# Plain fp32 for the first feature group and the router logits, and new engine orders, in a three-layer transformer kernel

## The chip, the cores and the metric

The kernel runs as one program on the 8 cores of one Trainium2 chip. Each core computes 128 rows of the result from its own inputs; no core talks to another. The metric is the device time of the slowest core in microseconds (us).

## The reference

x has shape (4, 256, 256). Three layers follow one another, each on a layer norm of x: x + 0.5 FFN, x + attention, x + 0.5 FFN (the same weights both times).

```python
# FFN: router, then 32 experts, all computed densely
probs = softmax(x @ gate.T); top 8 of 32; 4 of them may be moved to one of the first 4 by a similarity table
combine = sum(one_hot(indices) * weights)
for wgu, wd, cw in experts:            # 256 -> 2*96 -> 256
    g, u = split(x @ wgu.T);  y += (silu(g) * u) @ wd.T * cw
# attention: 16 heads of 16, one shared key and value, causal
out = softmax(mask(q @ k.T / 4)) @ v;  out @ Wo + bo
```

All of it is in fp32.

## The kernel before

A core owns one tile of 128 rows (OWN) and needs the other 128 rows of its sequence (OTHER) for keys and values. So the first FFN is computed for both tiles, the attention and the second FFN for OWN alone.

The 32 x 96 expert features are laid out as 6 groups of 512. A *unit* is one tile with one group; the first layer has 12 units, the last has 6 (12 to 17). `UNITS` sets their order: the groups below `PAIRED` alternate between the tiles, then OWN runs through the rest, then OTHER. A unit does this:

- `GU u a`, for the halves a = 0 and 1: TensorE multiplies x^T with 256 gate and 256 up columns into one of three banks `gu`; ScalarE takes silu (or a tanh form for units in `TANH_UNITS`) into `h`; VectorE multiplies by the up part. A bank is free when that is done (`hidden_done`).
- `CW u`: GpSimd multiplies `h` by the combine weights `cw` of the tile (L294), which the router steps R1a to R2g of VectorE give.
- `TR u`: TensorE transposes h into the one bank `tr`; ScalarE rounds it to `ht_hi`, VectorE takes the rest, `ht_lo`. A transpose waits for the rest of the unit before.
- `DN u`: the down product, added up in the bank `dn`.

Products of fp32 accuracy are made of fp32r ones (one pass of TensorE): both operands are split into a rounded part and a rest, and `split_product` (L741) adds hi·hi, hi·lo and lo·hi. x^T is split in `XT` (ScalarE `xt_hi`, VectorE `xt_lo`); the weights arrive in 18 chunks of 512 KB by SyncE's queue, two gate-and-up chunks and one down chunk a group. `W n` is ScalarE's rounded copy of chunk n in the order of `CHUNK_OF`, `WL n` the rest, on VectorE (L650) or GpSimd (L383). The second FFN reads the same split weights. `RL` is the router's product with the gate, which is split too (`GW`).

Each engine walks its own list of steps, written out by hand: `PE_STEPS`, `ACT_STEPS`, `DVE_STEPS`, `POOL_STEPS`. Semaphores carry every dependence, so a list's order decides only who waits. `FL n` in TensorE's list is a run of `FILLS[n]` filler products of bf16, 128x512, whose result nobody reads; those of the first layer write `dn`. The rest of the steps belong to the norm (LN), the attention (QV, KT, QT, SC scores, PT transposed probabilities, PV, AT, OW) and the running sum (XA).

## Time and profile before

| | |
|---|---|
| three runs, median | 136.86 us (136.75 to 137.12) |
| profiled execution, whole | 137.02 us |
| its span, slowest core | 135.2 us (134.6 to 135.2 over the cores) |
| TensorE busy | 122.5 us, 91% |
| VectorE busy | 81.8 us, 60% |
| ScalarE busy | 68.2 us, 50% |
| GpSimd busy | 53.8 us, 40% |
| DMA | 10.84 MB, nearly all before 40 us |

The span runs from the first to the last instruction of a core; some 1.8 us of the measured time lie outside it. PE is TensorE, PEld its weight loads, DVE VectorE, ACT ScalarE, POOL GpSimd, SP SyncE. Durations of single products contain their latency; how fast TensorE works is read from the distance of their starts. The stages can be told by what TensorE writes: the first layer up to 79.8 us, the attention up to 103.5, the last layer up to 132.7.

### The profile page before, as it was taken

The numbers are of one execution on the slowest core, as the hardware profiler recorded it, in microseconds if no ns is written. First come the engines' busy times: TensorE is split into PE (matmuls) and PEld (weight loads), VectorE is DVE, ScalarE is ACT, GpSimd is POOL, SyncE is SP. The second block draws the span as 40 slices with busy tenths as digits, with TensorE's granted clock in tenths as the row PEclk, the third lists the DMA queues.
The fourth block names the chain that finished last, engine by engine and source line by source line (L and its number), as shares of the span: only waits on it lengthen the run. The fifth ranks groups of instructions, "written<-read, shape, count | busy, mean of one in ns | idle before, by whom it ended". The sixth has DMA issues, their size and how long they took to land.

```text
span 135.2 us, 2439 instructions; the slowest of 8 cores (134.6 to 135.2 us)
## 1 busy us (share of the span) xinstructions
PE 122.5 (91%) x882; PEld 99.2 (73%) x882; DVE 81.8 (60%) x190; ACT 68.2 (50%) x142; POOL 53.8 (40%) x70
## 2 busy tenths in 40 slices
PE   0399888999899999999999899999986999999992
PEld 0238565856799989898898787778735788888991
DVE  0645899899998637636622555386643788333331
ACT  3137795385686186341351997699311832443310
POOL 4331008529994994494130325163101000913300
DMA  5799999999810000000000000000000000000001
GB/s 86 161 336 306 308 343 281 286 379 357 220 66 0 0 5 2 0 0 0 7 0 0 0 0 5 0 0 5 5 0 0 0 2 0 0 7 0 0 0 39
DMA packets 3948, 10.84 MB, mean 80 GB/s; under 512 B 864, under 2 KB 1376, under 8 KB 3936
## 3 DMA queue, kind: packets, MB, share of 16 engines
q1 hardware_dynamic: 3936, 10.69, 26.1%
q8 instruction: 7, 0.11, 0.4%
q14 instruction: 5, 0.04, 0.1%
HBM read 10.55 MB, written 0.13 MB: 79 GB/s over the span
## 4 chain that ended last, share of the span: by engine, by line
PE 76%; DVE 13%; ACT 4%; issue 3%; DMA 2%; POOL 0%; DVEq 0%
PE gu L730 30%; PE dn L730 25%; PE job L730 9%; PE tr L823 6%; DVE w_lo L650 5%; PE job L887 3%; DMA x<-x_in 2%; PE job L770 1%; DVE h L664 1%; ACT L497 1%; ACT L468 1%; DVE cw L646 1%; ACT probs L497 1%; DVE stats L546 1%; PE job L865 1%
## 5 line engine op out<-in xcount | busy, mean ns | idle before, releaser
L294 POOL TENSOR_TENSOR h<-h,cw 128x512 f32<-128x512 f32 x18 | 23.6, 1327 | 33.4 <-DVE h L664 16.6
L730 PE MATMUL gu<-w_hi,xt_hi 128*128 128x512 f32 x72 | 30.2, 420 | 2.4 <-DVE h L664 2.3
L730 PE MATMUL gu<-w_lo,xt_hi 128*128 128x512 f32 x72 | 28.3, 393 | 0.0
L670 DVE TENSOR_TENSOR ht_lo<-tr,ht_hi 128x512 fp32r<-128x512 f32 x18 | 12.4, 690 | 20.0 <-ACT ht_hi L422 20.0
L730 PE MATMUL gu<-w_hi,xt_lo 128*128 128x512 f32 x72 | 22.5, 393 | 0.0
L422 ACT ACTIVATE ht_hi<-tr 128x512 fp32r<-128x512 f32 x18 | 10.8, 599 | 21.1 <-PE tr L823 21.1
L650 DVE TENSOR_TENSOR w_lo<-raw,w_hi 128x1024 fp32r<-128x1024 f32 x13 | 18.7, 1448 | 2.4 <-ACT w_hi L422 2.4
L422 ACT ACTIVATE w_hi<-raw 128x1024 fp32r<-128x1024 f32 x18 | 18.5, 1058 | 0.9 <-DMA raw<-weights 0.9
L730 PE MATMUL dn<-w_hi,ht_hi 128*128 128x256 f32 x72 | 18.8, 296 | 0.0
L730 PEld LDWEIGHTS gu<-w_hi,xt_hi 128*128 128x128 f32 x72 | 13.7, 190 | 5.9 <-DVE w_lo L650 1.9
L730 PE MATMUL dn<-w_lo,ht_hi 128*128 128x256 f32 x72 | 17.7, 278 | 0.0
L383 POOL TENSOR_TENSOR w_lo<-raw,w_hi 128x1024 fp32r<-128x1024 f32 x5 | 13.1, 2632 | 7.4 <-ACT w_hi L422 7.4
L730 PEld LDWEIGHTS gu<-w_hi,xt_lo 128*128 128x128 f32 x72 | 13.5, 188 | 3.1
L730 PEld LDWEIGHTS gu<-w_lo,xt_hi 128*128 128x128 f32 x72 | 13.7, 191 | 2.1
L730 PEld LDWEIGHTS dn<-w_lo,ht_hi 128*128 128x128 f32 x72 | 13.6, 189 | 0.1
L730 PEld LDWEIGHTS dn<-w_hi,ht_hi 128*128 128x128 f32 x72 | 13.5, 188 | 0.2
L730 PE MATMUL dn<-ident_b 128*128 128x512 bf16 x43 | 13.0, 445 | 0.0
L468 ACT ACTIVATE h<-gu 128x256 f32<-128x256 f32 x20 | 7.5, 385 | 7.9 <-PE gu L730 7.8
L730 PE MATMUL dn<-w_hi,ht_lo 128*128 128x256 f32 x72 | 11.4, 280 | 0.0
L823 PE MATMUL tr<-ident,h 128*128 128x128 f32 x72 | 10.9, 274 | 0.3
L468 ACT ACTIVATE h<-gu,rstd 128x256 f32<-128x256 f32 x12 | 5.7, 474 | 8.7 <-PE gu L730 8.7
L823 PEld LDWEIGHTS tr<-ident,h 128*128 128x128 f32 x72 | 8.5, 140 | 2.1 <-issue 0.6
(149 smaller groups left out, 184.8 us busy)
## 6 DMA issues: line engine op xcount, KB each, us to landing
raw<-weights SPq DMA_DIRECT2D x18, 512.0 KB, 14.4
raw_qvk<-qvk_w SPq DMA_DIRECT2D x1, 400.0 KB, 15.1
x<-x_in SPq DMA_DIRECT2D x2, 128.0 KB, 2.7
wo_sb<-wo SPq DMA_DIRECT2D x1, 256.0 KB, 15.7
bo_sb<-bo SPq DMA_DIRECT2D x1, 128.0 KB, 15.7
out_x<-x SPq DMA_DIRECT2D x1, 128.0 KB, 1.7
sim_bd<-sim SPq DMA_DIRECT2D x4, 4.0 KB, 6.6
gate_raw<-gate_t SPq DMA_DIRECT2D x1, 32.0 KB, 6.0
```

What stands on the lines that cost most here:

```text
L294: V.tensor_tensor(mine, mine, cw[:, t, :, None].to_broadcast([P, E, EF]), ALU.mult).then_inc(weighed, 1)
L383: V.tensor_tensor(w_lo[:, c, :], raw[:, c, :], w_hi[:, c, :].bitcast(f32), ALU.subtract)\
L422: return nc.scalar.activation(out_, in_, ACT.Copy, scale=scale)
L468: nc.scalar.activation(mine, gates, ACT.Silu, scale=rstd[:, t:t + 1] if late else 1.0).then_inc(gate_done, 1)
L497: ins = nc.scalar.activation(probs[:, c % 2, a, :], job_bank(step)[:, a * P:(a + 1) * P], ACT.Exp, bias=neg_max[:, t, HB * c + a:HB * c + ...
L546: link(V.bn_stats(stats[:, t, :], x[:, t, :]))
L646: V.tensor_reduce(cw[:, 0:nt, :], prod8.rearrange("p i k e -> p i e k"), AX, ALU.add).then_inc(cw_ready, 1)
L650: V.tensor_tensor(w_lo[:, c, :], raw[:, c, :], w_hi[:, c, :].bitcast(f32), ALU.subtract)\
L670: V.tensor_tensor(ht_lo[:, n % 2, :], tr_bank[:, 0:FC * P], ht_hi[:, n % 2, :].bitcast(f32), ALU.subtract).then_inc(ht_ready, 1)
L730: return nc.tensor.matmul(out_, lhs, rhs, start=start, stop=stop, **kw)
L823: ins = nc.tensor.transpose(tr_bank[:, j * P:(j + 1) * P], h[:, n % HR, j * P:(j + 1) * P], ident[:])
L887: ins = nc.tensor.transpose(dst[:, a * P:(a + 1) * P], probs[:, c % 2, a, :], ident[:])
```

## The change

- `NATIVE` = 1: for group 0 of the first layer the GU products are plain fp32, `raw` weights with a whole copy of x^T, `xt`. ScalarE makes it in a new step `XF`, ahead of XT, for norms 0, 1 and 4. Group 0's gate-and-up chunks are still split, for the last layer, but last of all (`SPLITS`), and their splits wait until the fp32 products have read x (`read_by_native`, since the rest and the raw weights may share memory).
- The router's logits are plain fp32 with the raw gate; the split of the gate goes.
- `PAIRED` is 3, `HR` (slots of h) 8, other units use tanh.
- `split_product` does all hi·hi terms first and waits for each rest where it is first used; GU takes x's rest before the weights' rest.
- The order of landing (`LOADS`) and of splitting are apart; loads 4 and 5 change places.
- All four lists and the filler counts are new.

```diff
@@ -27,7 +27,7 @@
 CHUNK = KC * HC
-HR = 6
+HR = 8
 GU_BANKS = 3
@@ -41,7 +41,8 @@
-PAIRED = 2
+PAIRED = 3
+NATIVE = 1
 UNITS = [(t, g) for g in range(PAIRED) for t in (OWN, OTHER)] + [(t, g) for t in (OWN, OTHER) for g in range(PAIRED, G)]
@@ -50,6 +51,7 @@
+WHOLE = (0, 1, 4)
@@ -69,35 +71,35 @@
 PE_STEPS = steps("""
-    XT 0, FL 0, XT 1, GU 0 0, RL 0, GU 0 1, GU 1 0, GU 1 1, R2a 0, GU 2 0, R2b 0 1, R2b 0 0, GU 2 1, GU 3 0, GU 3 1, GU 4 0,
-    FL 1, FL 2, GU 4 1, FL 3, TR 0, GU 5 0, GU 5 1, TR 1, DN 0, GU 6 0, TR 2, DN 1, GU 6 1, DN 2, TR 3, GU 7 0, DN 3, TR 4,
-    GU 7 1, GU 8 0, TR 5, DN 4, DN 5, TR 6, GU 8 1, GU 9 0, TR 7, GU 9 1, DN 6, TR 8, DN 7, GU 10 0, TR 9, GU 10 1, XT 2,
-    GU 11 0, QV 0, KT 0, GU 11 1, QT 1, QT 0, DN 8, DN 9, SC 0 0, TR 10, SC 0 1, DN 10, TR 11, PT 0 0, DN 11, PT 0 1, SC 0 2,
...
+    XT 0, FL 0, XT 1, GU 0 0, RL 0, GU 0 1, GU 1 0, R2a 0, R2b 0 1, R2b 0 0, FL 1, GU 1 1, GU 2 0, GU 2 1, GU 3 0, FL 2, GU 3 1,
+    GU 4 0, FL 3, GU 4 1, GU 5 0, TR 0, GU 5 1, TR 1, DN 0, DN 1, TR 2, GU 6 0, GU 6 1, TR 3, DN 2, DN 3, GU 7 0, TR 4, GU 7 1,
+    GU 8 0, TR 5, DN 4, GU 8 1, GU 9 0, TR 6, GU 9 1, DN 5, TR 7, DN 6, GU 10 0, TR 8, DN 7, DN 8, GU 10 1, GU 11 0, XT 2, TR 9,
+    QV 0, KT 0, GU 11 1, QT 1, QT 0, TR 10, SC 0 0, DN 9, SC 0 1, TR 11, DN 10, PT 0 0, DN 11, PT 0 1, SC 0 2, SC 0 3, PV 0 0,
+    FL 4, PV 0 1, XT 3, PT 0 2, KT 1, QV 1, FL 6, PT 0 3, SC 1 0, SC 1 1, FL 7, SC 1 2, PV 0 2, PT 1 0, SC 1 3, PV 0 3, PT 1 1,
+    PT 1 2, FL 10, PV 1 0, PV 1 1, PT 1 3, FL 12, PV 1 2, PV 1 3, AT 0, FL 13, AT 1, OW 0, OW 1, FL 16, XT 4, RL 1, FL 17,
+    GU 12 0, GU 12 1, GU 13 0, R2a 1, GU 13 1, R2b 1 0, GU 14 0, GU 14 1, GU 15 0, GU 15 1, GU 16 0, GU 16 1, TR 12, GU 17 0,
+    TR 13, DN 12, TR 14, DN 13, GU 17 1, TR 15, DN 14, TR 16, DN 15, TR 17, DN 16, DN 17""")
 ACT_STEPS = steps("""
-    XT 0, GW, W 0, W 1, XT 1, W 2, RL 0, GU 0 0, GU 0 1, W 3, W 4, GU 1 0, GU 1 1, R2a 0, W 5, W 6, GU 2 0, GU 2 1, GU 3 0,
-    GU 3 1, W 7, GU 4 0, W 8, W 9, TR 0, GU 4 1, W 10, GU 5 0, W 11, TR 1, W 12, W 13, GU 5 1, TR 2, W 14, W 15, GU 6 0, GU 6 1,
-    TR 3, TR 4, GU 7 0, GU 7 1, W 16, WQ, TR 5, W 17, GU 8 0, TR 6, GU 8 1, TR 7, GU 9 0, GU 9 1, TR 8, GU 10 0, GU 10 1, XT 2,
...
+    XF 0, XT 0, XF 1, XT 1, W 0, RL 0, GU 0 0, R2a 0, W 1, GU 0 1, GU 1 0, GU 1 1, W 2, GU 2 0, W 3, GU 2 1, GU 3 0, GU 3 1, W 4,
+    W 5, W 6, GU 4 0, W 7, GU 4 1, TR 0, W 8, TR 1, GU 5 0, GU 5 1, W 9, W 10, TR 2, GU 6 0, TR 3, GU 6 1, W 11, W 12, GU 7 0,
+    W 13, TR 4, WQ, GU 7 1, GU 8 0, TR 5, W 14, GU 8 1, W 15, TR 6, GU 9 0, GU 9 1, W 16, TR 7, W 17, TR 8, XT 2, GU 10 0,
+    GU 10 1, QV 0, GU 11 0, TR 9, KT 0, QT 1, QT 0, GU 11 1, TR 10, SC 0 0, TR 11, SC 0 1, PT 0 0, PT 0 1, SC 0 2, SC 0 3, XT 3,
+    PT 0 2, KT 1, PT 0 3, SC 1 0, SC 1 1, PT 1 0, SC 1 2, PT 1 1, CM 0, SC 1 3, PT 1 2, CM 1, PT 1 3, AT 0, AT 1, XF 4, XT 4,
+    GU 12 0, GU 12 1, RL 1, R2a 1, GU 13 0, GU 13 1, GU 14 0, GU 14 1, GU 15 0, GU 15 1, GU 16 0, TR 12, TR 13, TR 14, GU 16 1,
+    GU 17 0, TR 15, GU 17 1, TR 16, TR 17""")
 DVE_STEPS = steps("""
-    LNa 0, LNe 0, LNb 0, LNa 1, LNe 1, XT 0, LNb 1, WL 0, XT 1, WL 1, RL 0, R1a 0, R1b 0, WL 2, R1c 0, R1d 0, GU 0 0, GU 0 1,
-    R1e 0, R1f 0, WL 3, WL 4, GU 1 0, R2b 0 0, R2x 0 0, GU 1 1, R2b 0 1, GU 2 0, GU 2 1, R2x 0 1, GU 3 0, R2c 0, R2d 0, R2e 0,
...
+    LNa 0, LNe 0, LNb 0, LNa 1, LNe 1, LNb 1, XT 0, XT 1, RL 0, R1a 0, R1b 0, R1c 0, R1d 0, R1e 0, R1f 0, GU 0 0, WL 0, GU 0 1,
+    R2b 0 0, R2x 0 0, GU 1 0, R2b 0 1, GU 1 1, R2x 0 1, GU 2 0, GU 2 1, R2c 0, WL 3, R2d 0, R2e 0, GU 3 0, WL 4, R2f 0, R2g 0,
+    GU 3 1, GU 4 0, WL 6, GU 4 1, TR 0, WL 7, TR 1, WL 8, GU 5 0, GU 5 1, TR 2, GU 6 0, WL 9, TR 3, WL 10, WL 11, GU 6 1, GU 7 0,
+    TR 4, WL 13, GU 7 1, TR 5, GU 8 0, GU 8 1, TR 6, WL 14, TR 7, WL 16, GU 9 0, GU 9 1, TR 8, XA 0, LNa 2, LNe 2, LNb 2, XT 2,
+    GU 10 0, GU 10 1, QV 0, GU 11 0, KT 0, TR 9, GU 11 1, SC 0 0, TR 10, SC 0 1, TR 11, XA 1, LNa 3, SC 0 2, LNe 3, SC 0 3,
+    LNb 3, PV 0, XT 3, KT 1, QV 1, SC 1 0, SC 1 1, SC 1 2, SC 1 3, PV 1, PT 1 0, PT 1 1, PT 1 2, PT 1 3, NO 0, NO 1, WL 17, OW,
+    LNa 4, LNb 4, XT 4, RL 1, LNe 4, R1a 1, R1b 1, R1c 1, GU 12 0, R1d 1, GU 12 1, R1e 1, R1f 1, R2b 1 0, GU 13 0, GU 13 1,
+    R2x 1 0, R2c 1, GU 14 0, GU 14 1, R2d 1, R2e 1, GU 15 0, R2f 1, R2g 1, GU 15 1, TR 12, GU 16 0, TR 13, TR 14, GU 16 1,
+    GU 17 0, TR 15, GU 17 1, TR 16, TR 17, XA 2""")
 POOL_STEPS = steps("""
-    LNp 0, LNp 1, ATC, GW, CONST, WL 5, WL 6, CW 0, CW 1, CW 2, CW 3, WL 7, PADS, CW 4, CW 5, WL 10, WL 13, CW 6, CW 7, CW 8, WQ,
...
+    LNp 0, ATC, LNp 1, CONST, WL 1, WL 2, CW 0, CW 1, CW 2, CW 3, CW 4, WL 5, PADS, CW 5, WL 12, CW 6, WQ, CW 7, WL 15, CW 8,
+    CW 9, LNp 2, CW 10, CW 11, QV 0, PT 0 0, PT 0 1, LNp 3, PT 0 2, QV 1, CS 0, PT 0 3, CS 1, CM 0, XA 0, CM 1, LNp 4, CW 12,
     CW 13, CW 14, CW 15, CW 16, CW 17""")
@@ -121,14 +123,17 @@
-TANH_UNITS = [6, 10]
-FILLS = {0: 11, 1: 2, 2: 10, 3: 0, 4: 5, 6: 3, 7: 4, 10: 2, 12: 4, 13: 2, 16: 6, 17: 0}
+TANH_UNITS = [7, 10, 12, 17]
+FILLS = {0: 6, 1: 0, 2: 0, 3: 7, 4: 5, 6: 0, 7: 6, 10: 0, 12: 2, 13: 3, 16: 5, 17: 0}
-LOADS = [(0, 0), (0, 1), (1, 0), (1, 1), (0, 2), (2, 0), (2, 1), (1, 2), (3, 0), (3, 1), (2, 2), (4, 0), (4, 1), (3, 2), (5, 0), (5, 1), (4, 2), (5, 2)]
-CHUNK_OF = [PARTS * g + p for g, p in LOADS]
+LOADS = [(0, 0), (0, 1), (1, 0), (1, 1), (2, 0), (0, 2), (2, 1), (1, 2), (3, 0), (3, 1), (2, 2), (4, 0), (4, 1), (3, 2), (5, 0), (5, 1), (4, 2), (5, 2)]
+LANDING = {PARTS * g + p: n for n, (g, p) in enumerate(LOADS)}
+SPLITS = [(1, 0), (1, 1), (2, 0), (0, 2), (2, 1), (1, 2), (3, 0), (3, 1), (2, 2), (4, 0), (4, 1), (3, 2), (5, 0), (5, 1), (4, 2), (5, 2)]
+SPLITS += [(0, 0), (0, 1)]
+CHUNK_OF = [PARTS * g + p for g, p in SPLITS]
@@ -152,6 +157,7 @@
+        xt = sb("xt", [P, 2, KC, P], f32)
...
@@ -264,6 +269,16 @@
+        def native(u):
+
+            return u < FIRST and UNITS[u][1] < NATIVE
+
+        def read_by_native(eng, c):
+
+            g, a = divmod(c, PARTS)
+            if g < NATIVE and a < 2:
+                eng.wait_ge(gu_done, 2 * UNITS.index((OTHER, g)) + a + 1)
         @block.sync
-                sp.dma_start(raw[:, CHUNK_OF[n], :], weights[CHUNK_OF[n]]).then_inc(raw_loaded[n], 16)
+                g, part = LOADS[n]
+                sp.dma_start(raw[:, PARTS * g + part, :], weights[PARTS * g + part]).then_inc(raw_loaded[n], 16)
@@ -374,12 +390,10 @@
-                elif name == "GW":
-                    pool.wait_ge(gate_hi_ready, 1)
-                    V.tensor_tensor(gate[:, :, 1, :], gate_raw[:], gate[:, :, 0, :].bitcast(f32), ALU.subtract).then_inc(gate_ready, 1)
...
+                    read_by_native(pool, c)
                     V.tensor_tensor(w_lo[:, c, :], raw[:, c, :], w_hi[:, c, :].bitcast(f32), ALU.subtract)\
                         .then_inc(w_by_pool, 1)
@@ -423,15 +437,15 @@
-                if name == "GW":
-                    act.wait_ge(gate_loaded, 16)
-                    copy(gate[:, :, 0, :], gate_raw[:]).then_inc(gate_hi_ready, 1)
-                elif name == "W":
-                    act.wait_ge(raw_loaded[n], 16)
+                if name == "W":
+                    act.wait_ge(raw_loaded[LANDING[CHUNK_OF[n]]], 16)
                     copy(w_hi[:, CHUNK_OF[n], :], raw[:, CHUNK_OF[n], :]).then_inc(w_hi_ready, 1)
...
+                elif name == "XF":
+                    filled(act, ("XT", n))
+                    copy(xt[:, NORM_TILE[n]].rearrange("p k n -> p (k n)"), job_bank(("XT", n))[:, 0:C]).then_inc(xt_ready, 1)
@@ -562,14 +576,15 @@
+                    if n in WHOLE:
+                        dve.wait_ge(xt_ready, WHOLE.index(n) + 1)
...
-                    parts = job_bank(step)[:, 0:nt * 2 * E].rearrange("p (i s e) -> p i e s", i=nt, s=2)
-                    V.tensor_reduce(logits[:, 0:nt, 0:E], parts, AX, ALU.add).then_inc(drained_sem(step), 1)
+                    V.tensor_copy(logits[:, 0:nt, 0:E], job_bank(step)[:, 0:nt * E].rearrange("p (i e) -> p i e", i=nt)).then_inc(drained_sem(step), 1)
@@ -738,14 +754,18 @@
-            def split_product(out_, terms, wait_lo=None, start=True, **kw):
-
-                parts = [(a_hi, b) for a_hi, _, b_hi, b_lo in terms for b in (b_hi, b_lo)]
-                parts += [(a_lo, b_hi) for _, a_lo, b_hi, _ in terms]
-                for m, (lhs, rhs) in enumerate(parts):
-                    if wait_lo and m == 2 * len(terms):
-                        wait_lo()
-                    ins = mm(out_, lhs, rhs, start and m == 0, m == len(parts) - 1, **kw)
+            def split_product(out_, terms, wait_lo=None, start=True, wait_b_lo=None, a_lo_first=False, **kw):
+
+                hi = [(a_hi, b_hi) for a_hi, _, b_hi, _ in terms]
+                with_b_lo = ([(a_hi, b_lo) for a_hi, _, _, b_lo in terms], wait_b_lo)
+                with_a_lo = ([(a_lo, b_hi) for _, a_lo, b_hi, _ in terms], wait_lo)
+                m = 0
+                for parts, ready in [(hi, None)] + ([with_a_lo, with_b_lo] if a_lo_first else [with_b_lo, with_a_lo]):
+                    if ready:
+                        ready()
+                    for lhs, rhs in parts:
+                        ins = mm(out_, lhs, rhs, start and m == 0, m == 3 * len(terms) - 1, **kw)
+                        m += 1
                 return ins
@@ -772,20 +792,11 @@
                     dst = claim(step)
                     norms = ROUTER_NORMS[n]
-                    for m in norms:
-                        hi_ready(pe, ("XT", m))
-                    if n == 0:
-                        pe.wait_ge(gate_ready, 1)
-                    nt = len(norms)
-                    both = [gate[:, k].rearrange("p s e -> p (s e)") for k in range(KC)]
-                    for i in range(nt):
+                    pe.wait_ge(gate_loaded, 16)
+                    for i, m in enumerate(norms):
+                        pe.wait_ge(xt_ready, WHOLE.index(m) + 1)
                         for k in range(KC):
-                            mm(dst[:, i * 2 * E:(i + 1) * 2 * E], xt_hi[:, i, k], both[k], i == k == 0, False, skip_group_check=True)
-                    for m in norms:
-                        drained(pe, ("XT", m))
-                    for i in range(nt):
-                        for k in range(KC):
-                            ins = mm(dst[:, i * 2 * E:(i + 1) * 2 * E], xt_lo[:, i, k], both[k], False, k == KC - 1, skip_group_check=True)
+                            ins = mm(dst[:, i * E:(i + 1) * E], xt[:, i, k], gate_raw[:, k, :], i == k == 0, k == KC - 1, skip_group_check=True)
                     ins.then_inc(job_filled, 1)
@@ -804,16 +815,29 @@
-                    if u < FIRST:
-                        load_split(pe, LOAD_OF[PARTS * g + a])
+                    chunk = PARTS * g + a
+                    split = LOAD_OF[chunk]
                     if i >= GU_BANKS:
                         pe.wait_ge(hidden_done, i - GU_BANKS + 1)
-                    first_of_norm = a == 0 and u in (0, 1, FIRST)
-                    if first_of_norm:
-                        hi_ready(pe, ("XT", norm_of(u)))
+                    if native(u):
+                        pe.wait_ge(raw_loaded[LANDING[chunk]], 16)
+                        pe.wait_ge(xt_ready, WHOLE.index(norm_of(u)) + 1)
+                        for k in range(KC):
+                            ins = mm(gu_banks[i % GU_BANKS][:, 0:HC], xt[:, t, k], raw[:, chunk, k * HC:(k + 1) * HC], k == 0, k == KC - 1)
+                        ins.then_inc(gu_done, 1)
+                        continue
+                    pe.wait_ge(w_hi_ready, split + 1)
+                    hi_ready(pe, ("XT", norm_of(u)))
+
+                    def low_x_ready():
+                        drained(pe, ("XT", norm_of(u)))
+
+                    def low_w_ready():
+                        load_split(pe, split)
+
                     ins = split_product(gu_banks[i % GU_BANKS][:, 0:HC],
                                         [(xt_hi[:, t, k], xt_lo[:, t, k], gu_w(w_hi, g, a, k), gu_w(w_lo, g, a, k)) for k in range(KC)],
-                                        wait_lo=(lambda: drained(pe, ("XT", norm_of(u)))) if first_of_norm else None)
+                                        wait_lo=low_x_ready, wait_b_lo=low_w_ready, a_lo_first=True)
                     ins.then_inc(gu_done, 1)
@@ -825,8 +849,14 @@
+                    split = LOAD_OF[PARTS * g + 2]
                     if n < FIRST:
-                        load_split(pe, LOAD_OF[PARTS * g + 2])
+                        pe.wait_ge(w_hi_ready, split + 1)
+
+                    def low_w_ready():
+                        if n < FIRST:
+                            load_split(pe, split)
+
...
                                           dn_w(w_hi, g, j), dn_w(w_lo, g, j)) for j in range(FC)],
-                                        wait_lo=lambda: pe.wait_ge(ht_ready, n + 1), start=n in (0, FIRST), skip_group_check=True)
+                                        wait_lo=lambda: pe.wait_ge(ht_ready, n + 1), wait_b_lo=low_w_ready, start=n in (0, FIRST), skip_group_check=True)
```

## Rows read from the trace of the kernel before

**Rows 1.** The page's busy tenths in 40 slices of the span, TensorE and VectorE.

```profile
PE   0399888999899999999999899999986999999992
DVE  0645899899998637636622555386643788333331
```

**Rows 2.** Busy time by stretch: length, each engine's busy microseconds (instructions), granted clock, DMA.

```profile
10.80:35.70 24.90, 22.53 (x104) 16.53 (x104) 22.28 (x53) 16.54 (x28) 11.41 (x8) 1.00 0.98 320
35.70:79.80 44.10, 43.72 (x299) 39.37 (x298) 25.75 (x45) 23.43 (x48) 24.16 (x20) 1.00 0.05 12
79.80:103.50 23.70, 22.03 (x300) 16.28 (x297) 14.09 (x35) 13.93 (x42) 7.17 (x13) 1.00 0.01 2
103.50:132.70 29.20, 28.82 (x173) 24.65 (x172) 15.35 (x48) 10.85 (x21) 7.17 (x9) 1.00 0.00 1
```

**Rows 3.** The chain of waits in time: start, length, what.

```profile
18.79 2.27 DVE w_lo L650 x2
...
29.80 3.96 DVE w_lo L650 x2
```

**Rows 4.** Timeline of TensorE at the start: start, length, instruction, idle before.

```profile
5.89 4.90 PE L730 MATMUL dn<-ident_b 128*128 128x512 bf16 x11
...
10.88 0.68 PE L730 MATMUL gu<-w_hi,xt_hi 128*128 128x512 f32 x1
...
17.33 0.47 PE L730 MATMUL gu<-w_hi,xt_hi 128*128 128x512 f32 x1 [0.95 <-DVE h L664]
...
27.48 2.76 PE L730 MATMUL dn<-ident_b 128*128 128x512 bf16 x12
...
34.24 0.47 PE L730 MATMUL gu<-w_hi,xt_hi 128*128 128x512 f32 x1 [0.76 <-DVE h L664]
```

**Rows 5.** The chain again: two halves of the gate-and-up product, twelve instructions.

```profile
53.92 2.77 PE gu L730 x12
```

**Rows 6.** The fp32 output product of attention: its second weight loads, the fillers behind.

```profile
99.44 0.30 PEld L730 LDWEIGHTS dn<-wo_sb,attn_t 128*128 128x128 f32 x2 [0.27 <-ACT attn_t L422]
...
99.98 1.46 PE L730 MATMUL tr<-ident_b 128*128 128x512 bf16 x6
```

**Rows 7.** Timeline of ScalarE at the start.

```profile
8.24 1.04 ACT L422 ACTIVATE w_hi<-raw 128x1024 fp32r<-128x1024 f32 x1
10.16 1.06 ACT L422 ACTIVATE w_hi<-raw 128x1024 fp32r<-128x1024 f32 x1 [0.88 <-DMA raw<-weights]
...
15.05 1.28 ACT L468 ACT_TABLE_LOAD   x1
```

**Rows 8.** The first fillers on core 2, its timeline of TensorE.

```profile
5.25 3.71 PE L730 MATMUL dn<-ident_b 128*128 128x512 bf16 x11
```

**Rows 9.** Timeline of VectorE: the first logits, and h of GU 4 0.

```profile
13.56 0.29 DVE L572 TENSOR_REDUCE logits<-job 128x64 f32<-128x128 f32 x1 [0.33 <-PE job L730]
...
33.69 0.41 DVE L664 SCALAR_TENSOR_TENSOR h<-h,gu 128x256 f32<-128x256 f32 x1
```

**Rows 10.** Splits by engine (minimum/median/maximum ns), and GpSimd's scalings beside and without them.

```profile
L650 DVE TENSOR_TENSOR w_lo<-raw,w_hi x13: 1204/1219/2230, 9.3 to 56.1; 128x1024 fp32r<-128x1024 f32 x13
L383 POOL TENSOR_TENSOR w_lo<-raw,w_hi x5: 2389/2423/3392, 20.7 to 47.1; 128x1024 fp32r<-128x1024 f32 x5
...
29.62 6.08 POOL L294 TENSOR_TENSOR h<-h,cw 128x512 f32<-128x512 f32 x4 [3.95 <-DVE cw L646]
...
114.75 4.12 POOL L294 TENSOR_TENSOR h<-h,cw 128x512 f32<-128x512 f32 x4 [9.62 <-DVE cw L646]
```

**Rows 11.** The hand-off to the last layer: ScalarE, then TensorE.

```profile
102.34 0.38 ACT L422 ACTIVATE xt_hi<-job 128x256 fp32r<-128x256 f32 x1 [2.95 <-PE job L770]
...
102.87 0.38 PE L730 MATMUL job<-gate,xt_hi 128*128 128x64 f32 x2 [0.56 <-ACT xt_hi L422]
...
103.48 0.48 PE L730 MATMUL gu<-w_hi,xt_hi 128*128 128x512 f32 x1
```

**Rows 12.** The chain at the end: the transpose of unit 15.

```profile
124.92 0.63 PE tr L823 x4
```

20 lines of the change are left out of this document (2 added, 18 removed).

## The prediction

> **What bounds the kernel now.** I read the busy shares by slice first. TensorE shows 8 and 9 from slice 3 to the end, with a dip only near 100 us, while VectorE shows 8 and 9 from about 13 to 40 us and 3 to 6 later [rows 1]. So two engines could set the pace early and one alone later. The table by stage says the same in microseconds [rows 2]: from 10.8 to 35.7 us VectorE is busy 22.28 of 24.90 and TensorE 22.53, and that still counts filler products; from 35.7 to 79.8 us TensorE has 43.72 of 44.10; in the attention stage up to 103.5 us it has 22.03 of 23.70; in the last expert layer 28.82 of 29.20. A gain must come from the first stretch, or from less TensorE work later.
>
> The chain of waits says which waits they are. In the stretch up to 35.7 us it leaves TensorE for VectorE again and again, longest in two weight splits of 2.27 us and two of 3.96 us [rows 3]. TensorE's own timeline shows the price [rows 4]: its first expert product starts at 10.88; it idles 0.95 us at 17.33 and 0.76 us at 34.24 for an h of VectorE, and it burns 12 fillers (27.48 to 29.90). The sixth unit's second half begins at 34.24 and, at 1.385 us a half (12 products in 2.77, [rows 5]), ends at 35.63. I take this point, twelve halves and one unit transposed, as the mark M.
>
> From 10.88 to M are 24.75 us. Needed in them: 12 x 1.385 = 16.6, TR 0 4 x 0.11, router products about 1.5 (estimate: eight small ones and six for the flip and the similarity, at 0.11 each): 18.5. The 0.11 is the distance of two weight loads, two of 0.19 in 0.30 [rows 6]. The other 6.2 are waits and fillers.
>
> **The change, part by part.**
>
> *Native first group.* Four halves (GU 0 and 1) become two fp32 products of 512 columns each instead of six products. The nearest row is the attention output, fp32 of 256 columns: one such product is two instructions; its second pair of weight loads starts at 99.44, the first product can start when a load is in (some 0.11 later), and the fillers behind it begin at 99.98 [rows 6]. That is 0.43 for 256 columns, 0.86 for 512, 1.71 for a half: +0.33 each, +1.3 us for four. Lower end: if width cost nothing, 0.86 a half, -2.1 for four. Upper end: the 1.2 GHz level, 3.42 a half, +8.1. I take +1.3, plus the cold part below.
>
> *The start.* FL 0 has 6 fillers, not 11. Eleven took 4.90 us here, from 5.89 [rows 4], so one is 0.427 us: 512 columns at the 1.2 GHz level, though the granted clock of rows 2 reads 1.00. Six end at 8.45, XT 1 then takes about 0.45, and GU 0 0 starts at 8.9. Its other inputs are there: the copy of chunk 0 started at 8.24, so that chunk had landed, and chunk 1 had at 10.16 [rows 7]. Before, chunk 0 had also to be rounded and its rest taken. TensorE begins 2.0 us earlier. On this core the products come at full rate only from about 11.1 (the first one of GU 0 0 takes 0.68, [rows 4]). GU 0 0 so does 2.1 us of work at half rate and ends at 11.7. Bounds: on core 2 the 11 fillers took only 3.71 [rows 8], so there the clock rose some 2 us earlier and the cold loss (1.05) nearly vanishes.
>
> *Router logits.* Four (then two) fp32 products of 32 columns are eight (four) instructions at 0.115, 0.9 us, as the eight of before; the gate's two small splits go. VectorE copies instead of adding pairs. Taken as 0; logits reach VectorE at 12.7 instead of 13.56 [rows 9].
>
> *Splits moved, three paired groups.* This is the large term. Between the logits at 13.56 and the end of GU 4 0's h at 34.10 [rows 9] VectorE is all but full: 20.5 us. It holds both router parts, nine halves of h and five weight splits: three at 1.22 and the two of 3.96, 7.6 together. After the change the same span of its list holds the same router steps and halves, but only WL 0, 3 and 4: group 0 needs no split, and units 4 and 5 share group 2. Three at 1.22 are 3.7, and none has GpSimd's scaling beside it, since that waits for the combine weights. Saved 3.9. Against it I put 0.6 idle: ScalarE loads its table (1.28, [rows 7]), copies R2a and W 1, and so gives GU 0 1's gate at 18.1. So h of GU 4 0 is done at 12.7 + 20.5 - 3.9 + 0.6 = 29.9, against 34.10.
>
> TensorE in the same time: RL 11.7 to 12.6; GU 0 1 to 14.4; GU 1 0 to 16.1; R2a and R2b to 17.3 with 0.6 idle for ScalarE's copy; GU 1 1 to 19.0; GU 2 0, 2 1, 3 0, 3 1 and 4 0 to 26.0 (five of 1.385, banks free in time); FL 3's seven to 27.5; GU 4 1 to 28.9; GU 5 0 waits for h of GU 3 1 (29.55) and ends at 31.0; TR 0 to 31.45; GU 5 1 to 32.85. GpSimd's two splits (2.42 each at the median, [rows 10]) start when ScalarE's copies of 17.8 and 20.5 are in, done by 22.9; GU 4 0 needs the second at 25. So M is at 32.85 instead of 35.63: **-2.8 us**. VectorE alone would give -4.1.
>
> *Behind M.* WL 6, 7 and 8 meet GpSimd's first five scalings. Alone a split is 1.2 and with GpSimd up to 2.23; four scalings take 4.12 alone and 6.08 beside the splits [rows 10]. With 2.0 each, WL 8 ends at about 37.0, and h of GU 5 0 (37.4) is in just before GU 6 1 asks at 38.0; WL 5, behind CW 4 on GpSimd, ends at 39.9 to 40.9 and DN 2 asks at 40.3. I allow +0.3 for this and later small stalls to 79.8 us, bound 0 to 1.2 (one more split late).
>
> The Trainium skill (SBUF — State Buffer, "SBUF: two separate sides") says that GpSimd and a VectorE instruction with two SBUF inputs exclude each other for a whole instruction. Rows 10 agree: 3.96 for two splits of 1.22. By that rule alone each collision costs the loser a whole instruction of the other, which the 2.0 already holds; were it a fair division instead, the sum would be 0.3 better.
>
> *HR 8.* Two more slots: no ScalarE wait on a transpose stands in the chain before, so 0; it costs 4 KB more a partition.
>
> *Attention.* FL 4 to 13 have 16 fillers instead of 20, 0.216 each. Where TensorE set the pace 4 fewer would give -0.9; but they stand in gaps of the softmax's path (probabilities, copies, subtractions), and XT 3 comes behind the same five fillers and two PV. QV 1 takes the place of FL 6's three. I take 0, bounds -0.9 and +0.9.
>
> *Hand-off to the last layer.* XF 4 takes the place of XT 4's copy at 102.34, XT 4 follows to 103.1 [rows 11]. RL needs only XF 4: 102.87 + 0.46 = 103.33, where the expert products now wait until 103.48 and effectively 103.55. -0.2. WL 17 sits in VectorE's 1.5 us gap before the output sum: 1.22 ends 0.3 before it is asked. Bound: with a split of 2.23, +0.7.
>
> *Last layer.* Unit 12 in tanh form moves ScalarE's table load from 105.4 to about 108, behind two gates; h of GU 13 0 comes at 110.5, and GU 14 1 asks at 110.6. Combine weights come about 1.5 us later than now, but TR 12 stands one half (1.385) later. 0, bounds 0 and +0.7. At the end three TR wait for the split of the one before (unit 15's four take 0.63 there, [rows 12], against 4 x 0.11); the new list has three such places too. 0.
>
> **Sum.** -2.8 + 0.3 - 0.2 = -2.7. The profiled execution has span 135.2 and 137.02 us in all; its 1.8 outside the span stay. 137.02 lies 0.16 over the median of 136.86, so -2.7 gives 134.2 by the median (134.3 by that run).
>
> **Rivals.**
> A. *Half the gain.* A wait I didn't see takes the place of one removed: ScalarE, which must run W 4, 5 and 6 (3.2 us) ahead of GU 4 0's gate. For it: with my 28.4 for that gate, 0.8 us later copies reach VectorE's line directly. Against it: chunks aren't late; at 320 GB/s [rows 2] one lands each 1.64 us, the ninth near 22, and W 6 reads it at 27. One more stall of a half, 1.385: 135.6.
> B. *Slower: the clock.* Fillers are what TensorE now does while it is cold. If the change's six, a transpose and fp32 products don't lift it to 2.4 GHz as eleven did, four native halves at 3.42 take 13.7 instead of 7.9 (6.8 + 1.05), less what the gaps of 1.2 us in between hide: +4.5. M at 37.3, 1.7 later than before: 138.6. Each microsecond at 1.2 GHz costs 0.5, so it decides from some 5.4 us more of it, a rise after 16.5. For it: all 11 fillers of this core were cold. Against: core 2 rose within them [rows 8], and TensorE stays without a gap from 5.4 on. The Trainium skill (TensorE: Matmul & The Clock Gate, "What's actually happening") has the low clock as the default which activity releases; an fp32 product is activity, so by that rule 134.2 stands.
> C. *Given back.* TensorE reaches attention 2.5 us earlier, and WL 17 (contended, +0.7), the gates of the last layer (+0.7) and the attention bound (+0.9) all fall badly: 136.5 to 136.9. For it: these places are planned to within 0.3 us. Against: three at once.
>
> **Numbers.** Forecast 0.62, A 0.20, B 0.10, C 0.08. The forecast's own range is 133.0 to 135.2. With A and the nearer part of C, and the lower ends (earlier clock -1.0, attention -0.9), 132.5 to 136.5. What a measurement here can tell from no change is about 0.3%, 0.4 us. Faster: forecast, A and little of C: 0.83. Same: most of C: 0.05. Slower: B and a rest: 0.12.
>
> **What would show it.** GU 0 0 starts near 8.9 and a warm native half takes 1.7. M near 32.9. Two splits of 2 us no longer in the chain. TensorE over 98% busy from M to the end of DN 11, near 77.2 us; the attention stage 23.5 long, the last layer 29.2. Wrong would be: a half of 0.9 or 3.4 (native price, clock), M later than 34.2 (A), GU 0 0's start unmoved, or a stage behind M longer than now by over 0.7 (C).

## The result: faster by 1 per cent, half of what was predicted

The changed kernel takes 135.56 us (median of 135.06, 135.54, 135.57 and 136.33), the kernel before 137.09 (nine executions). The ratio is 0.9895, with an interval of 0.9863 to 0.9927: 1.5 us less by the medians, 1.4 by the ratio, where 2.7 were predicted and the range ended at 135.2. Twelve of seventeen executions of the changed kernel (five of nine here, seven of eight in e17), and some of several kernels below, took 146 to 151 us with a granted clock of 0.81 to 0.83 on one to three pairs of cores; the kernel before had none like them, what brings them on was not found, and the comparisons of times leave them out, while the traces of e15 and e17 are of such executions, each with two disturbed cores.

The profiled execution took 135.54 us with a span of 133.7 (before 137.02 and 135.2). Its busy tenths in 40 slices, the columns of [rows 1]:

```profile
PE   0399899989999999999998999999888999999992
...
DVE  0522978998969691774475454456864878155531
...
PEclk9999999999999999999999999999999999999999
```

Core 6, which the rows of before are from, by stage, with the columns of [rows 2]:

```profile
8.61:32.86 24.25, 23.18 (x94) 14.96 (x94) 18.85 (x50) 15.50 (x26) 9.31 (x7) 1.00 1.01 333
32.86:77.28 44.42, 43.94 (x297) 39.12 (x296) 28.37 (x48) 26.85 (x52) 25.35 (x20) 1.00 0.09 19
77.28:100.84 23.56, 21.64 (x294) 15.63 (x292) 14.57 (x36) 13.98 (x42) 7.58 (x14) 1.00 0.01 1
100.84:130.56 29.72, 29.37 (x173) 24.64 (x172) 16.83 (x52) 10.71 (x21) 7.17 (x9) 1.00 0.01 2
```

The first line begins with GU 0 0, the second with DN 0, the third behind DN 11, the fourth with GU 12 0, up to DN 17's end. Read the VectorE column (the third): 18.85 us where it was 22.28 on the same stretch [rows 2]. Its load went down and the stretch got shorter. Then read the lengths: behind DN 0 TensorE is as full as it was, and two of the three stages are longer. That is where the gain went.

I read the same four marks from the timeline of each of the eight cores. The table gives medians in us; the stages behind DN 0 agree within 0.1 us between cores (but for e14, where three cores need 49.8 us in the third), so 0.1 is a difference here. The start of DN 0 scatters more between the cores, by 0.8 us in the kernel before and 2.1 us in e5.

| kernel | GU 0 0 starts | DN 0 starts | to DN 11's end | to GU 12 0 | to DN 17's end | time |
|---|---|---|---|---|---|---|
| before | 10.33 | 35.42 | 43.78 | 23.67 | 29.16 | 137.09 |
| changed | 8.59 | 32.84 | 44.39 | 23.55 | 29.71 | 135.56 |
| e17_changed_again | 8.53 | 32.71 | 44.40 | 23.55 | 29.72 | 135.90 |
| e5_reorder_alone | 9.84 | 33.00 | 44.37 | 23.56 | 30.09 | 136.30 |
| e12_native_alone_2 | 8.55 | 34.31 | 44.62 | 23.55 | 29.31 | 136.89 |
| e14_third_pair_2 | 10.87 | 34.29 | 48.21 | 23.67 | 29.16 | 141.62 |
| e16_tr10_first_b | 8.65 | 32.52 | 43.62 | 23.60 | 29.32 | 134.45 |

Before to changed: -2.58 up to DN 0, +0.61, -0.12, +0.55; the sum is -1.54. The time column is from several sets of executions, each with the kernel before beside it: 137.09 for the changed kernel, 137.06 for e5, 137.21 for e12, 137.64 for e14, 136.92 for e16 and e17.

The chain of waits of the changed kernel on core 6 (start, length, what):

```profile
5.83 2.56 PE dn L746 x6
8.39 0.43 PE job L790 x2
8.81 2.38 PE gu L746 x4
11.20 0.81 PE job L746 x8
12.01 3.52 PE gu L746 x8
...
25.51 1.23 DVE w_lo L666
...
33.11 1.90 PE dn L746 x16
```

It runs through the six fillers into XT 1 and GU 0 0, which takes 2.38 us, partly at half rate. The two native halves behind it take 3.52, 1.76 each. The two splits of 3.96 and the two of 2.27 [rows 3] are gone; one split of 1.23 is left.

### The profile page after: what moved, and what is told of

Its sections match the earlier page's. It is cut to its first block, busy times and chain, and to the rows that moved or that the text cites. A ratio compares the mean times of both kernels' runs of the same rounds, so it can differ in the third digit from the quotient of the medians.

```text
span 133.7 us, 2415 instructions; the slowest of 8 cores (132.2 to 133.7 us)
## 1 busy us (share of the span) xinstructions
PE 121.7 (91%) x859; PEld 96.2 (72%) x859; DVE 81.5 (61%) x194; ACT 69.0 (52%) x144; POOL 53.1 (40%) x69
## 4 chain that ended last, share of the span: by engine, by line
PE 85%; DVE 5%; ACT 3%; issue 2%; DMA 2%; POOL 0%; DVEq 0%
PE gu L746 39%; PE dn L746 24%; PE job L746 10%; PE tr L847 6%; PE job L917 3%; DMA x<-x_in 2%; PE job L790 2%; DVE w_lo L666 1%; DVE cw L661 1%; ACT qs L436 1%; ACT w_hi L436 1%; DVE stats L560 1%; DVE p_lo L720 1%; DVE prod L659 0%; ACT p_hi L436 0%
## 5 line engine op out<-in xcount | busy, mean ns | idle before, releaser
L746 PE MATMUL gu<-w_hi,xt_hi 128*128 128x512 f32 x64 | 21.5, 417 | 0.5 <-DVE h L680 0.5
L746 PE MATMUL gu<-w_lo,xt_hi 128*128 128x512 f32 x64 | 20.1, 395 | 0.0
L746 PE MATMUL gu<-w_hi,xt_lo 128*128 128x512 f32 x64 | 20.0, 393 | 0.0
L746 PEld LDWEIGHTS gu<-w_hi,xt_hi 128*128 128x128 f32 x64 | 10.9, 189 | 3.1 <-DVE h L680 1.4
L746 PE MATMUL dn<-w_hi,ht_hi 128*128 128x256 f32 x72 | 12.6, 297 | 0.0
L746 PE MATMUL dn<-w_lo,ht_hi 128*128 128x256 f32 x72 | 11.5, 281 | 0.0
L680 DVE SCALAR_TENSOR_TENSOR h<-h,gu 128x256 f32<-128x256 f32 x20 | 8.0, 413 | 4.3 <-ACT h L482 4.2
L746 PEld LDWEIGHTS dn<-w_hi,ht_hi 128*128 128x128 f32 x72 | 9.8, 189 | 0.2
L746 PEld LDWEIGHTS dn<-w_hi,ht_lo 128*128 128x128 f32 x72 | 9.8, 189 | 0.0
L746 PEld LDWEIGHTS dn<-w_lo,ht_hi 128*128 128x128 f32 x72 | 9.8, 189 | 0.0
```

Of the source, the lines that this page charges most:

```text
L680: ins = V.scalar_tensor_tensor(mine, mine, rstd[:, t:t + 1] if norm_of(u) in CENTRED else 1.0, up, ALU.mult, ALU.mult)
L746: return nc.tensor.matmul(out_, lhs, rhs, start=start, stop=stop, **kw)
```

## Experiments

**What makes the gain up to DN 0.** First the new lists without fp32 expert products.

```
-NATIVE = 1
+NATIVE = 0                       # W, WL of group 0 early again
-FILLS = {0: 6, ...}
+FILLS = {0: 11, ...}
```

> The changed kernel with NATIVE = 0: group 0 is rounded and split again and multiplied in three parts, its two splits early as before (ScalarE's copies behind XT 0, VectorE's behind XT 0 and XT 1), and FL 0 has 11 fillers; the new order of the lists, three paired groups, eight slots of h and the fp32 router stay. Theory (the gain at the start is mostly the work that group 0 no longer needs, on TensorE's start and on VectorE, and the rest is order): GU 0 0 starts at 10.3 as in the kernel before, DN 0 at 34.5 to 35.4 instead of 32.8 (median of the cores); the total 136.8 to 137.5. Rival (the new order and the third pair give the gain by themselves): DN 0 at or before 33.5, total under 136.

Measured: DN 0 at 33.00, total 136.3 (0.993 of before, 0.990 to 0.996). My theory fell; the rival has DN 0 right and its total, under 136, wrong. With group 0 split and multiplied in three parts DN 0 comes 0.16 us later than with the fp32 products, no more. VectorE's timeline on core 6 shows why the two splits cost nothing there: they stand where it has nothing else to do (the bracket is the idle time before).

```profile
8.44 1.23 DVE L666 TENSOR_TENSOR w_lo<-raw,w_hi 128x1024 fp32r<-128x1024 f32 x1 [1.23 <-ACT w_hi L436]
11.45 0.42 DVE L582 TENSOR_TENSOR xt_lo<-job,xt_hi 128x256 fp32r<-128x256 f32 x1 [1.78 <-ACT xt_hi L436]
11.79 1.22 DVE L666 TENSOR_TENSOR w_lo<-raw,w_hi 128x1024 fp32r<-128x1024 f32 x1
```

GU 0 0 starts 1.25 us later (9.84 against 8.59), but the stretch from there to DN 0 is 23.00 instead of 24.32, since a split half takes 1.385 and a native one 1.76. The start itself scatters: e10 and e18 below have the same steps up to it and begin at 10.11 and 10.27. The total is higher than DN 0 says because this run's last layer is 0.38 longer than the changed kernel's, 30.09: TensorE waits ahead of GU 14 0 for an h that stands behind VectorE's R2x 1, 0.36 later here. I did not find why.

The other half of the pair: the lists of before, with fp32 products for group 0 (the fp32 router logits and the new product order stay).

```
-    ... GW, W 0, W 1, XT 1 ...   (ScalarE)   -    ... WL 0, XT 1, WL 1 ...  (VectorE)
+    XF 0, XT 0, XF 1, XT 1 ...               +    ... XT 1 ... TR 8, WL 16, XA 0 ... NO 1, WL 17
+    ... TR 8, W 16, W 17                     +FILLS[0] = 6, PAIRED = 2, HR = 6
```

> The kernel before in its own order (two paired groups, six slots of h, its own lists and fillers), but with group 0's gate and up products and the router logits in plain fp32, the two splits of group 0 put late (ScalarE's behind TR 8, VectorE's behind TR 8 and NO 1), and six fillers in FL 0. Theory (the end of the last layer and the stretch from DN 0 to DN 11 lost 0.55 and 0.61 us by their new lists alone): DN 0 at 33.0 to 34.0, from there to DN 11's end 43.8 as in the kernel before, the last layer 29.2, total 134.6 to 135.6, that is the same as the changed kernel or better. Rival (without the third pair and the new lists the freed time isn't used): DN 0 stays at 35, the total at 136.5 to 137.

Measured: DN 0 at 34.47, but 44.78 behind it; 136.96 and 137.28. Inconclusive, because my own edit got in the way: WL 16 sat between TR 8 and the layer norm, and TensorE waited for XT 2.

```profile
60.06 1.23 DVE L666 TENSOR_TENSOR w_lo<-raw,w_hi 128x1024 fp32r<-128x1024 f32 x1 [0.25 <-ACT w_hi L436]
...
63.78 0.41 PE L790 MATMUL job<-ident,xn 128*128 128x128 f32 x2 [0.69 <-DVE xn L575]
```

> e6_native_alone with the split WL 16 on VectorE right behind WL 15 (and ScalarE's copy W 16 behind TR 6), no longer between TR 8 and the layer norm that XT 2 waits for. Theory (the 0.85 us that TensorE waited for XT 2 there were that split): the stretch from DN 0 to DN 11's end falls from 44.77 to 43.9 to 44.0, and the total to 0.9 below e6_native_alone, some 136.2. Rival (TensorE arrives there earlier than the layer norm can be ready in any order): the wait stays at 0.5 or more.

Measured: 44.62, where 43.9 to 44.0 was expected: the wait ahead of XT 2 goes, and one of 0.7 us appears ahead of a transpose at 58.69. The total is 136.89, 0.9976 of before (0.9956 to 0.9996).

```profile
54.39 3.23 DVE L666 TENSOR_TENSOR w_lo<-raw,w_hi 128x1024 fp32r<-128x1024 f32 x2
...
58.69 0.63 PE L847 MATMUL tr<-ident,h 128*128 128x128 f32 x4 [0.53 <-DVE ht_lo L686]
```

This wait is again one of my edit: WL 16, now right behind WL 15, holds VectorE for 3.23 us, and what hands the bank of the transposes back comes late. So in the old lists the fp32 products bring DN 0 forward by 1.1 us, 0.84 of it is lost behind, and 0.3 us is what this placing of the late splits leaves. What a better one would leave no run shows.

Then the third pair alone, on the kernel before. The first attempt moved six splits:

```
-PAIRED = 2
+PAIRED = 3
-    ... GU 3 1, WL 8, WL 9, GU 4 0, TR 0, GU 4 1, GU 5 0, WL 11, TR 1, WL 12, TR 2, WL 14, GU 5 1, WL 15 ...
+    ... GU 3 1, GU 4 0, TR 0, GU 4 1, GU 5 0, WL 8, TR 1, WL 9, TR 2, WL 11, GU 5 1, WL 12, TR 3, WL 14 ...
```

> The kernel before with group 2 paired too (PAIRED = 3), no native product: its own lists and fillers, but VectorE's splits WL 8 and 9, which no unit now needs before unit 6, stand behind GU 5 0 and TR 1 instead of ahead of GU 4 0 (WL 11, 12, 14 and 15 one place later, ScalarE's W 8 and 9 behind GU 4 1), and DN 8, now the last product of the own tile, ahead of GU 10 0. Theory (the large term of the gain up to the mark is that two splits of some 3.96 us no longer stand between the logits and GU 4 0's h): DN 0 at 33.0 to 34.0 us (median of the cores) instead of 35.42, the total 135.5 to 136.5 as far as the later stretches hold. Rival 1 (the slack comes from all the lists together, or from the fp32 products): DN 0 at 35 or later. Rival 2 (the third pair is paid for at the start of attention, where one product fewer is left to cover it): DN 0 earlier, but the stretch from DN 0 to DN 11's end 0.3 to 1.0 us longer than 43.78.

Measured: DN 0 at 34.39, between the theory's bound and rival 1's, and 49.20 behind it, five times what rival 2 allowed; 141.45. TensorE waited there for the splits that I had put later, so this run does not tell the pair's own effect. The second attempt moved two and cut the fillers:

```
+    ... GU 3 1, GU 4 0, TR 0, GU 4 1, WL 8, GU 5 0, WL 9, WL 11, TR 1 ...     FILLS {1: 0, 2: 7, 3: 0}
```

> The kernel before with the third pair and only two splits moved: VectorE's WL 8 behind GU 4 1 and WL 9 behind GU 5 0, ScalarE's W 8 and 9 behind TR 0, the other splits where they were, DN 8 ahead of GU 10 0, and 7 fillers ahead of GU 4 1 instead of 12 (FL 1 and 2). Theory (the two splits of 3.96 us ahead of GU 4 0's h are the large term): DN 0 at 33.5 to 34.2 us instead of 35.42, and the stretch behind it 0.5 to 1.5 us longer than 43.78, since GU 6 0 waits for the splits that now come late in lists made for two pairs. Rival (the order of all the lists is what counts, the third pair alone is nothing): DN 0 at 35.0 or later.

Measured: DN 0 at 34.29. GU 0 0 started 0.54 later than in the kernel before (the gate weights' landing is ahead of it in the chain); counted from that start, DN 0 comes after 23.41 us instead of 25.05. So the two splits moved, with the third pair and five fillers fewer, are worth 1.6 of the 2.05 that everything new in e5 gives (25.05 to 23.00). The fillers are part of it: e9 moved the same two and more, kept all twelve, and needs 23.98. The chain on core 7 shows where they went:

```profile
31.98 1.90 ACT w_hi L422 x2
33.88 0.28 ACT h L468
34.18 0.42 DVE h L664
34.60 2.46 DVE w_lo L650
37.06 0.33 DVE h L664
37.40 2.81 DVE w_lo L650 x2
40.20 0.61 DVE ht_lo L670
```

The same splits, beside GpSimd's scalings, now stand ahead of GU 6 0 and TR 2, and the stretch is 4.4 us longer, not the 0.5 to 1.5 I expected. The pair moves the due time of two splits by one unit. The new lists also run DN 0 and DN 1 ahead of GU 6 0; I take it that this makes the later due time a gain, but no run has it alone.

**Fewer fillers at the start.** FL 0 from 6 to 3.

> The changed kernel with 3 fillers in FL 0 instead of 6. Theory (the start is a serial chain: x landing, XT 0, the fillers, XT 1, GU 0 0): GU 0 0 starts up to 1.28 us earlier (3 x 0.427), at 7.7 or when its chunk has landed, its products at half rate, so DN 0 0 to 0.7 us earlier and the total with it. Rival (the fillers are what lifts the clock, so the rise comes later by as much as they are cut): GU 0 0 takes longer by what it starts earlier, DN 0 unmoved or up to 1 us later.

Measured: GU 0 0 starts at 7.76 (0.83 earlier) and DN 0 at 32.85, unmoved in the median of the cores. The rival held there, but the slowest core sets the time: one execution took 135.66, the other three 137.93 to 138.78, and in each of the three one or two cores have spans of 136.1 to 136.9 at a granted clock of 1.00, where the others have 134.5 at most. So with three fillers fewer three of four executions are 2.4 to 3.2 us above the changed kernel's 135.56. Core 7 shows how:

```profile
8.63 3.78 PE L746 MATMUL gu<-raw,xt 128*128 128x512 f32 x4 [0.94 <-DMA raw<-weights]
12.20 1.75 PE L746 MATMUL job<-gate_raw,xt 128*128 128x32 f32 x8
13.77 5.50 PE L746 MATMUL gu<-raw,xt 128*128 128x512 f32 x8
```

Two native halves take 5.50 us, where the timeline of a core at full rate has 3.68, and eight router instructions 1.75, not 0.97. The core works at half rate, the 1.2 GHz level, until about 19.9 us, behind 0.94 us of idle ahead of GU 0 0. Core 2 did the same; they reach DN 0 at 36.62 and 36.13, 3.8 and 3.3 us behind the median, not far from the 4.5 of the prediction's rival B.

**Behind DN 0.** Four tries at the +0.61. The first is the product order.

```
-for parts, ready in [(hi, None)] + [with_a_lo, with_b_lo] ...
+parts = [(a_hi, b) for ... for b in (b_hi, b_lo)] + [(a_lo, b_hi) ...]
```

> The changed kernel with the product order of the kernel before: high times high and high times low in turns, then low times high, and the weights' low parts waited for ahead of the first product. Theory (the stretch behind the mark M is 0.7 to 1.0 us longer because of the gap at 69.5 and single late inputs, not because of the order): the DN products stay at 1.42 to 1.44 and the GU halves at 1.385 to 1.40, the total is 0 to +0.8 us against the changed kernel (a low part is now waited for two products earlier, in places). Rival (the new order costs, since each product of low x or low weights now reloads what an alternating one kept): DN falls to 1.41, the stretch to the end of DN 11 is 0.4 us shorter, the total -0.4.

Measured: 44.53 (+0.14) behind DN 0, 29.60 (-0.11) in the last layer; 136.03 and 136.84. The DN products fall from 17.82 to 17.61 us over twelve of them, the GU halves rise from 17.01 to 17.34 (starts to next starts, summed). Each theory had one half right; the sum is +0.03.

The gap ahead of SC 0 0 in the changed kernel:

```profile
68.96 0.63 PE L847 MATMUL tr<-ident,h 128*128 128x128 f32 x4
69.98 0.38 PE L746 MATMUL job<-ident_b,hide 128*128 128x512 bf16 x1 [0.40 <-ACT qs L436]
```

```
-    QT 1, QT 0, TR 10, SC 0 0, DN 9, SC 0 1, TR 11
+    QT 1, QT 0, DN 9, TR 10, SC 0 0, SC 0 1, TR 11
```

> The changed kernel with DN 9 moved ahead of TR 10 on TensorE, so that one product more stands between QT and SC 0 0. Theory (the gap of about 1.0 us at 69.1 to 70.5 is ScalarE's two copies of q, 0.46 and 0.60, which TensorE waits for with nothing to do): the gap falls to under 0.2 us, DN 11's end and the total come 0.8 to 1.0 us earlier. Rival (DN 9's transposed h is itself late or the bound is the softmax's path behind SC 0 0, not TensorE): DN 11 ends earlier but the attention stage gets longer by as much, total 0.

Measured: 44.18, 0.2 less, not 0.8 to 1.0; 0.9864 (0.9799 to 0.9929), 135.41. The gap moved: TensorE now waited 0.63 us ahead of TR 11. I suspected the third pair, which makes DN 8 the last product of the own tile, and moved the own tile's end forward, on top of the two gains found so far (e11 below).

```
-    GU 10 0, TR 8, DN 7, DN 8, GU 10 1, GU 11 0, XT 2, TR 9, QV 0
+    TR 8, DN 7, DN 8, GU 10 0, GU 10 1, XT 2, GU 11 0, TR 9, QV 0
```

> e11_native_best with the end of the own tile half a unit earlier: TensorE runs TR 8, DN 7 and DN 8 ahead of GU 10 0, then GU 10 0, GU 10 1, XT 2, GU 11 0, TR 9, QV 0 (ScalarE's XT 2 behind GU 10 0, VectorE's GU 10 0 ahead of its XT 2). Theory (the +0.6 us from DN 0 to DN 11's end is the third pair's: the own tile, which attention waits for, ends one unit later, and one product fewer covers QV, the copies of q and the softmax; a half of 1.385 us more behind XT 2 covers some of it): the wait of 0.33 ahead of QV 0 goes, the one of 0.63 stays or halves, the stretch falls from 44.2 to 43.6 to 43.9, total 134.5 to 134.8. Rival (it is the number of changes of kind of work on TensorE and the new product order): the stretch stays at 44.2 within 0.1. Rival 2 (TR 8's h isn't ready that early, GpSimd scales it): a wait ahead of TR 8 takes it back, total 135 or more.

Measured: 44.14 against 44.23. The wait of 0.33 ahead of QV 0 went, one of 0.24 ahead of TR 8 came, the 0.63 stayed. The rival's number held. The timeline names the cause of the 0.63:

```profile
72.27 0.69 DVE L712 TENSOR_REDUCE neg_max<-job 128x4 f32<-128x512 f32 x1 [1.28 <-PE job L746]
...
72.88 0.68 DVE L686 TENSOR_TENSOR ht_lo<-tr,ht_hi 128x512 fp32r<-128x512 f32 x1
...
73.71 0.63 PE L847 MATMUL tr<-ident,h 128*128 128x128 f32 x4 [0.56 <-DVE ht_lo L686]
```

All transposes share one bank. VectorE frees it with TR 10's subtraction, which stands behind SC 0 0's row maximum in its list, while TensorE wants it for TR 11. One step swapped on VectorE:

```
-    SC 0 0, TR 10, SC 0 1, TR 11
+    TR 10, SC 0 0, SC 0 1, TR 11
```

> e13_own_earlier with VectorE's TR 10 (the low part of unit 10's transposed h) ahead of SC 0 0's row maximum. Theory (TR 11 waits 0.63 us for the bank of the transposes, which VectorE frees only behind that maximum): the wait falls to under 0.1 us, the maximum comes 0.5 later but behind it ScalarE is loading its table until 73.4 anyway, so PT 0 0 waits 0 to 0.2; DN 0 to DN 11's end 43.6 to 43.8, total 134.3 to 134.6. Rival (the softmax's path sets the end of the stretch): a wait of 0.5 or more appears ahead of PT 0 0, the stretch stays at 44.15.

> e11_native_best with the same one move (VectorE's TR 10 ahead of SC 0 0). Theory: the stretch from DN 0 to DN 11's end 44.23 to 43.7, total 134.5. Rival: a wait ahead of PT 0 0 of the same size, 135.0 as before.

Measured: 43.60 and 43.62. The theory holds in both: the wait is gone and none came ahead of PT 0 0. This is a gain of its own and does not undo the +0.61: the kernel before has a wait of the same size close by, 0.62 ahead of PT 0 0. Core 6 of e16:

```profile
71.78 0.69 DVE L686 TENSOR_TENSOR ht_lo<-tr,ht_hi 128x512 fp32r<-128x512 f32 x1 [1.11 <-ACT ht_hi L436]
...
72.38 1.28 DVE L712 TENSOR_REDUCE neg_max<-job 128x4 f32<-128x512 f32 x2
72.75 0.66 PE L847 MATMUL tr<-ident,h 128*128 128x128 f32 x4
```

e15: 133.78 and 134.42, ratio 0.978 (0.972 to 0.984); e16: 133.99, 134.45 and 134.71, ratio 0.9815 (0.976 to 0.987).

**The fillers of attention.** FL 4, 7, 12 and 13 to 0.

> The changed kernel without the 16 filler products of the attention stage (FL 4, 7, 12 and 13). Theory (they stand in gaps of the softmax's path): the stage keeps its 23.7 us within 0.3, and the total with it. Rival 1 (TensorE sets the stage's pace): 16 x 0.216 = 3.4 us shorter. Rival 2 (they hold TensorE's clock up): the granted clock falls in the stage or in the first expert products of the last layer, total +1 us or more.

Measured: 140.98, and the attention stage is 27.40, +3.85. Rival 2 held, by stage on core 6 (the value ahead of the last two is the granted clock):

```profile
76.84:90.00 13.16, 12.13 (x125) 10.42 (x123) 7.14 (x17) 8.37 (x24) 5.92 (x10) 0.64 0.01 1
90.00:105.02 15.02, 13.16 (x155) 9.85 (x154) 8.03 (x19) 5.76 (x18) 1.72 (x4) 0.52 0.01 1
105.02:134.68 29.66, 29.30 (x173) 24.65 (x172) 16.84 (x52) 10.72 (x21) 7.19 (x9) 1.00 0.01 2
```

Sixteen fillers of 0.216 us are 3.5 us of TensorE work, and without them the granted clock falls to 0.52, about the 1.2 GHz level, and the stage is 3.85 us longer, though TensorE is nowhere idle for more than 0.65 us in it. The change took only four of the former twenty away and lost nothing by it (1.00 throughout).

**The last layer.** First only its end as before, then the whole of it.

```
-    GU 16 0, GU 16 1, TR 12, GU 17 0, TR 13, DN 12, TR 14, DN 13, GU 17 1 ...
+    GU 16 0, TR 12, GU 16 1, GU 17 0, TR 13, DN 12, GU 17 1, TR 14, DN 13 ...
```

> The changed kernel with the end of the last layer in the order of before: on TensorE and ScalarE from GU 16 0 on, on VectorE from TR 12 on (GU 17 0 and DN 12 between the transposes, three of them late, not four). Theory (the last layer's +0.56 comes half from the fourth late transpose and half from GU 14, which waits): the last layer is 0.3 us shorter, total -0.3. Rival (the last layer's surplus is all at GU 14, behind the later combine weights): 0 at the end.

Measured: 30.34, that is +0.63; 136.11. Both theories missed. The chain leaves TensorE at 109.8 for the router's steps on VectorE and GpSimd's scaling, and TR 12 starts at 114.54 behind 0.55 us of idle: the combine weights come later in the new lists, and TR 12 can't stand where it did.

> The changed kernel with the whole last layer, from FL 16 on, in the lists of the kernel before on TensorE, ScalarE and VectorE, and units 12 and 17 in the sigmoid form. Theory (the last layer's +0.55 us is all order: a fourth late transpose, one more switch of work on TensorE, and GU 14 0 late): the stretch from GU 12 0 to DN 17's end is 29.16 again instead of 29.71, the total -0.5. Rival (it comes from the new product order or from the late splits of group 0): 29.6 or more, total unchanged.

Measured: 29.32, 135.38 and 135.34. The theory held, but for 0.16 us. The chain at the end of the changed kernel, then of this one:

```profile
107.02 8.47 PE gu L746 x36
...
117.32 0.10 issue
117.42 0.63 PE tr L847 x4
118.05 1.42 PE dn L746 x12
119.47 0.09 issue
119.56 0.63 PE tr L847 x4
...
124.94 0.63 PE tr L847 x4
...
127.08 0.63 PE tr L847 x4
```

```profile
106.07 8.36 PE gu L746 x36
...
122.86 0.63 PE tr L847 x4
...
124.99 0.63 PE tr L847 x4
...
127.12 0.63 PE tr L847 x4
```

A transpose of 0.44 us is one that follows freely, one of 0.63 one that waited, with some 0.10 of issue ahead of it. The changed lists have four such, the old ones three, as [rows 12] and its two companions. Each is a transpose with only one product (1.4 us) between it and the transpose before; with two products between them none waits. It is the one bank again: ScalarE's copy and VectorE's subtraction (0.60 and 0.69 us) must be through. The fourth costs 0.63 + 0.10 - 0.44 = 0.29, the 36 instructions of GU 13 to 16 another 8.47 - 8.36 = 0.11: together the 0.39.

**Put together.** The last layer of before and DN 9 ahead of TR 10, on the lists without and with fp32 products; then the first of them with the swap of e16, and the changed kernel again.

> The new order without fp32 expert products (as e5_reorder_alone), with the last layer in the lists of the kernel before and DN 9 ahead of TR 10. Theory (the parts add): DN 0 at 33.0, 44.2 to DN 11's end, 23.6 of attention, 29.2 for the last layer; against e5_reorder_alone (136.3) 0.8 + 0.2 = 1.0 less: 135.3, and against the kernel before 0.987. Rival (what is taken from the last layer is given back, as GU 14's wait of 0.38 is in the combine weights' own chain): 136.

> The changed kernel with the last layer in the lists of the kernel before and DN 9 ahead of TR 10. Theory (the parts add): DN 0 at 32.8, 44.2 to DN 11's end, 23.6, 29.3; against the changed kernel (135.56) 0.4 + 0.2 less: 135.0, against the kernel before 0.985. Rival: one of the two is given back, 135.4.

> e16_tr10_first_b without fp32 expert products (group 0 split as in the kernel before, 11 fillers in FL 0; that is e10_split_best with VectorE's TR 10 ahead of SC 0 0). Theory (the fp32 products move 1.1 us from behind GU 0 0's start to ahead of it and are worth 0.2 to 0.3 in all): DN 0 at 32.9, 43.65, 23.6 and 29.3 us, total 134.6 to 134.9 against 134.45 with them. Rival (they are worth nothing, 0.3 was scatter of the input's landing): 134.4 or less.

> The changed kernel as it is, beside the others on one chip. 135.5 us, with stages as in its first trace: DN 0 at 32.8, 44.4, 23.6 and 29.7 us (medians of the cores).

Measured: e10 135.25 in the median of five (0.9852, 0.982 to 0.988); e11 134.99 (0.9838, 0.981 to 0.987); e18 135.08 (0.9833, 0.980 to 0.987); e17 135.90. The parts add: e5 to e10 is 1.05 us, expected 1.0. The fp32 products are worth 0.25 (e10 to e11, the same set of executions) and, with e16's swap, 0.6 on the time (e18 to e16; the eight-core medians at DN 17's end, 129.82 and 129.22, say the same). But e18 and e16 are from two chips, whose kernel before took 137.25 and 136.92: against these they gain 2.2 and 2.5, so 0.3 is left, and the starts scatter by as much. e16, at 134.45, is faster than both kernels.

## Why the prediction was half right

Its direction and its gain up to DN 0 were right, its size was not: 135.56 lies above the range of 133.0 to 135.2. Three steps failed: the last layer put at 0, the stretch behind M put at +0.3, and core 6's gain taken for the kernel's. By its own steps, on core 6, the core it was worked out on:

- *GU 0 0 at 8.9, native half 1.7.* Measured 8.81 and 1.76. The width did cost, and the 256-column row was the right one to scale [rows 6].
- *Splits moved, three pairs, M at 32.85.* Measured M at 32.36 and DN 0 at 33.11 in the chain, with no split of 3.96 left. By the timeline DN 0 starts 3.2 earlier than before, 0.4 better than forecast. The step's reason stands for the most part: two splits out of VectorE's full stretch, with the pair and five fillers fewer, are 1.6 us of it (e14). What the prediction did not see is that with the new lists the fp32 products hardly matter for it: group 0's splits sit in idle time. It charged them +1.3 and credited the start with -2.0; against e5 they are +1.3 and -1.25, against the later starts of e10 and e18 -1.5 to -1.7.
- *Behind M +0.3.* This step failed, in its size and in its reason. Measured +0.67 on core 6, 0.61 in the median. I had priced VectorE's splits beside GpSimd's scalings at 2.0 us each; they take 1.71, 1.55 and 1.42 and hold TensorE up nowhere, while GpSimd's five scalings take 1.62 each against 1.03 alone [rows 10]:

```profile
29.07 1.71 DVE L666 TENSOR_TENSOR w_lo<-raw,w_hi 128x1024 fp32r<-128x1024 f32 x1
32.24 1.55 DVE L666 TENSOR_TENSOR w_lo<-raw,w_hi 128x1024 fp32r<-128x1024 f32 x1
34.38 1.42 DVE L666 TENSOR_TENSOR w_lo<-raw,w_hi 128x1024 fp32r<-128x1024 f32 x1
...
28.64 8.09 POOL L309 TENSOR_TENSOR h<-h,cw 128x512 f32<-128x512 f32 x5 [6.21 <-DVE cw L661]
```

  The Trainium skill ("SBUF — State Buffer", "SBUF: two separate sides") has a VectorE instruction with two SBUF inputs and a GpSimd one that reads SBUF exclude each other for the whole of the one that starts first. By the trace a split then loses 0.2 to 0.5 us and a scaling 0.6, both less than the other's whole instruction (1.03 and 1.22). What the stretch has more, by the distances of TensorE's starts from DN 0 to DN 11: the small products around XT 2 and QV +0.32, which is a wait of 0.33 for XT 2's parts ahead of QV 0; the transposes and what waits behind them +0.26; the DN products +0.23, their new order (17.82, in e1 17.61); the GU halves -0.15. Only the product order was tried alone, and it comes to nothing over all; with the wait of 0.33 gone (e13) the stretch is 0.09 shorter, since another comes. So where the time is can be read, but why the new lists need it stays in part open. The largest gap, 0.64 ahead of SC 0 0, is only the 0.62 that stood ahead of PT 0 0 before. The view that would have told me is TensorE's timeline from 63 to 78 us laid beside the new list, step by step; I read the busy shares there (43.72 of 44.10) and took "full" for "no risk".
- *Attention 0, hand-off -0.2.* The two together are -0.12. RL starts on XF 4 alone, as forecast. The bounds of 0.9 either way were for four fillers fewer and held. What they left out is the clock: e4 shows +3.85 for taking all sixteen that are left.
- *Last layer 0.* This step failed: +0.58 on core 6. 0.39 of it is order, which e7 takes back, and 0.29 of that a plain misreading: I counted three late transposes in the new list, and there are four (TR 13, 14, 16 and 17). I did not put the condition behind [rows 12] into words, one product between two transposes; with it the count can be read off the list. 0.16 stays with the old lists in place (e7, e12, e18 all have 29.3); the old product order takes 0.11 off (e1, on the changed lists), and the rest I have not separated.
- *The core.* Core 6 was the latest before, 0.5 behind the others, and its DN 17 ends 2.06 earlier. After the change the latest is core 0. The slowest core's span moved by 1.5, as the median of the cores did. Scaling core 6's gain to the kernel's overstated it by half a microsecond.

The terms: -2.8 became -3.2, +0.3 became +0.67, -0.2 became -0.11, 0 became +0.58, and 0.5 for the core: -1.5 instead of -2.7. Rival A's number (135.6) is what came, but not by its mechanism, since ahead of M nothing stalled that was not reckoned with. Nearest in kind is rival C, time given back behind M, but not at its places: neither the attention stage nor the gates of the last layer cost anything, and both stages that grew stayed under its mark of 0.7. Rival B's mechanism exists (e8, e4), but six fillers were enough to keep clear of it.

## What to carry to other kernels

When lists of several engines are redone for a gain in one stretch, check each later stretch for what it hides now, step by step, and count the waits that the new order makes; a stage at 98 per cent busy has little to give and can lose. A change with a headline and a reorder in it should be priced as two: here the reorder alone is 0.8 us (e5, 1.1 without its odd wait in the last layer), and the fp32 products alone are 0.3 in the old lists (e12, with a wait of its own making) and 0.25 in the new ones (e10 to e11). And a gap that moves when one engine's list is changed is often freed by another engine's: look at who hands back the buffer, not at who is late with the data.

## What the runs showed of the hardware

The chip gave two things that I had not expected. Cores of one execution get to full rate at different times, with the same list and the same work ahead: GU 0 0 took 1.72 us on core 1 and 2.83 on core 4 of the changed kernel, whose granted clock reads 1.00 on both. The two start GU 0 0 within 0.01 us of each other and reach DN 0 at 31.97 and 33.09, so the difference goes through in full. DN 0 spreads over 1.4 us between the cores where it spread over 0.8 before, and the slowest core sets the time. And fillers in the gaps of attention, no more than 3.5 us in 23.6, decide whether the granted clock stays at 1.00 or falls to 0.52 for the rest of the stage, with no idle stretch over 0.65 us (e4).
